# The projection loop of a fused layer: its last tile normalised on another engine, x loaded in eight parts, filler matmuls

## What was changed

- x is loaded in eight parts of eight tiles in place of 16, 16, 16, 8 and 8; the three U factors are loaded by SyncE ahead of x, in place of ScalarE's queue.
- The fourth tile of `xnr` is made by VectorE in one step from x (mean and the product of both reciprocal roots), just before x is overwritten; GpSimd keeps the stores and the stacking of K.
- `xn_ready` counts tiles, not chunks; ScalarE waits for one tile at a time. GpSimd waits only for the first root.
- TensorE runs one filler ahead of the transposes of each chunk from 4 on, into the bank that the transposes will write. It waits for the masks (`const_ready`) before the loop, not behind it.
- Q and K of the second chunk are projected at chunks 9 and 10, not 5 and 6; GpSimd's stacking of its K moves from chunk 10 to 14.
- VectorE runs three chunks ahead in the loop, not four.

```diff
--- before.py
+++ after.py
@@ -308,7 +308,7 @@
         bank = [t_ps[0][:], t_ps[1][:], m_ps[0][:], m_ps[1][:], pv_ps[0][:], pv_ps[1][:], free_ps[0][:], free_ps[1][:]]
         turn_ps, score_ps = bank[4:6], bank[0:2]
 
-        X_PARTS = (16, 16, 16, 8, 8)
+        X_PARTS = (8,) * (tiles // 8)
         X_FROM = [sum(X_PARTS[:k]) for k in range(len(X_PARTS))]
         assert sum(X_PARTS) == tiles
         x_loaded = [s.sem(f"x_loaded{k}") for k in range(len(X_PARTS))]
@@ -320,7 +320,7 @@
         first_ready, diag_cleared = s.sem("first_ready"), s.sem("diag_cleared")
         fold_pe, fold_act, bias_ready = s.sem("fold_pe"), s.sem("fold_act"), s.sem("bias_ready")
         stats_done, ln_step, ln_ready = s.sem("stats_done"), s.sem("ln_step"), s.sem("ln_ready")
-        xn_ready, xnr_act, xnr_pool = s.sem("xn_ready"), s.sem("xnr_act"), s.sem("xnr_pool")
+        xn_ready, xnr_act, xnr_dve = s.sem("xn_ready"), s.sem("xnr_act"), s.sem("xnr_dve")
         xt_turned, xt_ready = s.sem("xt_turned"), s.sem("xt_ready")
         xn_stored, xt_stored = s.sem("xn_stored"), [s.sem(f"xt_stored{k}") for k in range(XB)]
         routed_t, by_expert_ready = s.sem("routed_t"), s.sem("by_expert_ready")
@@ -409,7 +409,7 @@
         HALVES = 2 * UNITS // 2
 
 
-        Q_AT, K_AT, V_AT = (1, 5), (2, 6), 4
+        Q_AT, K_AT, V_AT = (1, 9), (2, 10), 4
         LATE_FOLD = (3, 5, 7)
         COUNT_AT, COUNT_COLS = 5, 56
         STACKS_PER = {3: 3, 4: 3, 5: 3, 6: 3} | {c: 2 for c in range(7, chunks)}
@@ -426,6 +426,8 @@
 
             @block.sync
             def _(sp):
+                for k, n in enumerate("qkv"):
+                    sp.dma_start(u_in[k], w[f"{n}_U"].rearrange("d h r -> d (h r)")).then_inc(qkv_loaded, 16)
                 for k, (first, n) in enumerate(zip(X_FROM, X_PARTS)):
                     sp.dma_start(x_all[:, first:first + n, :], env["x_tiles"][:, first:first + n, :]).then_inc(x_loaded[k], 16)
                 sp.dma_start(out_u, w["out_U"]).then_inc(mats_loaded, 16)
@@ -605,7 +607,7 @@
                                    blank.rearrange("p n d -> p (n d)")).then_inc(zero_filled, 16)
 
                 def store_xn(c):
-                    pool.wait_ge(xn_ready, c + 1)
+                    pool.wait_ge(xn_ready, TPC * (c + 1))
                     pool.dma_start(env["xn_tiles"][:, c * TPC:(c + 1) * TPC, :], x_all[:, c * TPC:(c + 1) * TPC, :]).then_inc(xn_stored, 16)
 
                 def load_weights(k):
@@ -631,13 +633,9 @@
                     for part in range(PARTS):
                         stack_k_part(c, b, part)
 
-                pool.wait_ge(ln_ready, 2)
+                pool.wait_ge(ln_ready, 1)
                 for c in range(chunks):
                     store_xn(c)
-                    if c >= XB:
-                        pool.wait_ge(xt_turned, c - XB + 1)
-                    tile = c * TPC + TPC - 1
-                    pool.tensor_scalar(xnr[c % XB][:, TPC - 1, :], x_all[:, tile, :], rstd2[:, tile:tile + 1], None, ALU.mult).then_inc(xnr_pool, 1)
                     if c == K_AT[0] + 4:
                         stack_k(at(0, 0), 0)
                     if c == K_AT[0] + 5:
@@ -728,8 +726,6 @@
 
                     return a.rearrange("p (a i b e) -> p a i b e", i=LANES, e=DH, a=2)[:, half]
 
-                for k, n in enumerate("qkv"):
-                    act.dma_start(u_in[k], w[f"{n}_U"].rearrange("d h r -> d (h r)")).then_inc(qkv_loaded, 16)
                 act.wait_ge(diag_cleared, 3)
                 for k, n in enumerate("qkv"):
                     by_pair = w[f"{n}_V"].rearrange("(j two) r e -> two r j e", two=2)
@@ -782,11 +778,11 @@
                         act.copy(w2[:].rearrange("p c d -> p (c d)"), bank[3]).then_inc(fold_act, 1)
 
                 def normalise_again(c):
-                    act.wait_ge(xn_ready, c + 1)
                     if c >= XB:
                         act.wait_ge(xt_turned, c - XB + 1)
                     for t in range(TPC - 1):
                         tile = c * TPC + t
+                        act.wait_ge(xn_ready, tile + 1)
                         last = act.activation(xnr[c % XB][:, t, :], x_all[:, tile, :], ACT.Identity, scale=rstd2[:, tile:tile + 1])
                     last.then_inc(xnr_act, 1)
 
@@ -891,7 +887,7 @@
 
                 copy_max(at(0, 0), 0, 0)
                 act.wait_ge(logits_copied, chunks)
-                act.wait_ge(xnr_pool, chunks)
+                act.wait_ge(xnr_dve, chunks)
                 for k in range(XB):
                     act.wait_ge(xt_stored[k], 16 * len(range(2 + (k - 2) % XB, chunks, XB)))
                 step(0, 0)
@@ -958,10 +954,12 @@
                         pe.matmul(bank[:], ident_b[:], mask_ts[:].rearrange("p i s -> p (i s)"), start=True, stop=True)
 
                 def turn(c):
-                    pe.wait_ge(xnr_act, c + 1)
-                    pe.wait_ge(xnr_pool, c + 1)
                     if c >= 2:
                         pe.wait_ge(xt_ready, c - 1)
+                    if c >= 4:
+                        keep_busy(turn_ps[c % 2])
+                    pe.wait_ge(xnr_act, c + 1)
+                    pe.wait_ge(xnr_dve, c + 1)
                     for t in range(TPC):
                         last = pe.transpose(turn_ps[c % 2][:, t * P:(t + 1) * P], xnr[c % XB][:, t, :], ident[:])
                     last.then_inc(xt_turned, 1)
@@ -1176,6 +1174,7 @@
                                 max_unit(at(half, d + ahead), m)
 
                 pe.wait_ge(router_loaded, 16)
+                pe.wait_ge(const_ready, 5)
                 turn(0)
                 turn(1)
                 score(0)
@@ -1204,7 +1203,6 @@
                     if c >= MAX_AT:
                         max_unit(at(0, 0), c - MAX_AT)
 
-                pe.wait_ge(const_ready, 5)
                 for m in range(LOOP_MAX, EARLY):
                     keep_busy(pv_ps[0])
                     max_unit(at(0, 0), m)
@@ -1268,9 +1266,13 @@
                 def normalise_x(c):
                     for t in range(TPC):
                         tile = c * TPC + t
-                        last = dve.tensor_scalar(x_all[:, tile, :], x_all[:, tile, :], mean[:, tile:tile + 1], rstd[:, tile:tile + 1],
-                                                 ALU.subtract, ALU.mult)
-                    last.then_inc(xn_ready, 1)
+                        if t == TPC - 1:
+                            if c >= XB:
+                                dve.wait_ge(xt_turned, c - XB + 1)
+                            dve.tensor_scalar(xnr[c % XB][:, t, :], x_all[:, tile, :], mean[:, tile:tile + 1], both_rstd[:, tile:tile + 1],
+                                              ALU.subtract, ALU.mult).then_inc(xnr_dve, 1)
+                        dve.tensor_scalar(x_all[:, tile, :], x_all[:, tile, :], mean[:, tile:tile + 1], rstd[:, tile:tile + 1],
+                                          ALU.subtract, ALU.mult).then_inc(xn_ready, 1)
 
                 def copy_logits(c):
 
@@ -1304,7 +1306,7 @@
                         dve.wait_ge(route, routed[0])
 
                     dve.wait_ge(logits_copied, chunks)
-                    dve.wait_ge(xnr_pool, chunks)
+                    dve.wait_ge(xnr_dve, chunks)
                     dve.wait_ge(xn_stored, 16 * chunks)
                     dve.wait_ge(first_ready, N_FIRST)
                     for k, rest in enumerate((logits, left)):
@@ -1497,10 +1499,9 @@
                 normalise_x(1)
                 add_biases()
                 normalise_x(2)
-                normalise_x(3)
                 for c in range(chunks):
-                    if c + 4 < chunks:
-                        normalise_x(c + 4)
+                    if c + 3 < chunks:
+                        normalise_x(c + 3)
                     copy_logits(c)
                     if c == LATE_FOLD[-1]:
                         add_mlp_bias()
```

## What the kernel has to compute

```python
xn = _layernorm(x)                                    # first normalisation
# in the attention, 16 heads of 8, low rank 48:
x = _layernorm(xn, ln1_g, ln1_b)                      # normalised again
Q = einsum('bsd,dhr,hre->bhse', x, q_U, q_V) + q_b    # K and V alike, then softmax, out_U, out_V, MLP
# in the experts:
logits = einsum('bsh,he->bse', xn, Wr)                # 9 experts, top 2 of them
out = x + attention(xn) + experts(xn)
```

## The kernel as it stood

| | us |
| --- | --- |
| time, median of 3 runs (lowest, highest) | 1005.05 (1002.71, 1005.29) |
| the profiled execution: its own time | 1001.88 |
| its span in the trace | 1000.1 |

### Its profile

How to read it: one execution, slowest core, us unless ns; L and a number is a source line. 1 busy time by engine, 2 the same in 40 slices (tenths; PEclk the granted TensorE clock), 3 DMA queues, 4 the chain that set the end, 5 groups by cost and what they waited for, 6 DMA issues and landing times. The chain is left out here.

```text
span 1000.1 us, 25249 instructions
## 1 busy us (share of the span) xinstructions
PE 949.5 (95%) x7676; PEld 740.7 (74%) x7710; DVE 693.9 (69%) x3179; ACT 534.2 (53%) x1248; POOL 437.6 (44%) x573
## 2 busy tenths in 40 slices
PE   3679999999999999999999989999999999999997
PEld 3446666666666666666666659999999999989996
DVE  5758989778777777777877845555555554558887
ACT  1662555555555555555555555555555555554442
POOL 9561221345555455445555425444444444430110
PEclk9788999999999999999999999999999999999999
DMA  9385463444554364433433123222222222248874
GB/s 244 116 251 194 179 213 111 137 133 133 152 146 137 107 174 130 139 104 121 131 111 113 42 71 90 65 65 65 65 65 65 65 65 62 75 128 240 231 213 135
DMA packets 135109, 127.12 MB, mean 127 GB/s; under 512 B 17290, under 2 KB 115716, under 8 KB 134980
## 3 DMA queue, kind: packets, MB, share of 16 engines
q1 hardware_dynamic: 111248, 67.76, 24.7%
q0 software_dynamic: 20592, 56.43, 17.6%
q10 hardware_dynamic: 3140, 1.33, 0.6%
HBM read 57.15 MB, written 42.60 MB: 100 GB/s over the span
## 5 line engine op out<-in xcount | busy, mean ns | idle before, releaser
L1439 DVE CUSTOM_DVE_ANT_0 att_masked_st<-att_m_ps,att_mask_st 128x128 bf16<-128x128 f32 (+1 forms) x1024 | 311.1, 353 | 101.5 <-PE att_m_ps L1036 51.7
L850 ACT ACTIVATE att_probs<-att_t_ps 128x512 f32<-128x512 f32 x384 | 228.9, 597 | 206.0 <-PE att_t_ps L1060 182.6
L1682 POOL DMA_INDIRECT y_scratch<-moe_y,moe_row_now x136 | 131.2, 965 | 153.2 <-issue 72.9
L666 POOL DMA_INDIRECT slot_x<-xs,att_slot_now x128 | 127.4, 995 | 153.0 <-PE att_t_ps L1060 130.1
L1930 DVE TENSOR_TENSOR moe_hidden<-moe_gate,moe_up_ps 128x352 f32<-128x352 f32 x136 | 70.9, 521 | 108.3 <-issue 76.6
L1759 PE MATMUL moe_y_ps<-w_down,moe_hidden_t 128*128 (+1 forms) x816 | 114.2, 276 | 1.7 <-issue 1.2
L1857 ACT ACTIVATE moe_gate<-moe_gate_ps 128x352 f32<-128x352 f32 x136 | 63.1, 464 | 94.3 <-PE moe_up_ps L1742 94.3
L1060 PE MATMUL att_t_ps<-att_mask_ts,att_ident_b 128*128 128x256 bf16 (+1 forms) x352 | 110.4, 314 | 0.0
L1759 PEld LDWEIGHTS moe_y_ps<-w_down,moe_hidden_t 128*128 128x128 f32 (+1 forms) x816 | 101.8, 191 | 3.7 <-issue 3.3
L1439 DVE DVE_READ_ACCUMULATOR2_ANT att_row_max<- 128x1 f32 x1024 | 84.3, 82 | 0.0
L1059 PE MATMUL att_t_ps<-att_odd_stack,att_k_stack 97*128 97x512 f32 x192 | 81.0, 424 | 2.2 <-DMA att_odd_stack<-att_neg_max 2.1
(11 more groups left out here) (268 smaller groups left out, 2046.3 us busy)
## 6 DMA issues: line engine op xcount, KB each, us to landing
att_k_stack<-att_qk_parts POOLq DMA_DIRECT2D x96, 128.0 KB
slot_x<-xs POOLq DMA_DIRECT2D x17, 516.0 KB, 3.3
xs<-slot_x SPq DMA_DIRECT2D x34, 258.0 KB
xs<-xn_scratch SPq DMA_DIRECT2D x32, 256.0 KB
mlp_rows<-y_scratch POOLq DMA_DIRECT2D x16, 512.0 KB, 5.6
even_stack<-att_qk_parts SPq DMA_DIRECT2D x192, 32.0 KB
att_odd_stack<-att_qk_parts SPq DMA_DIRECT2D x192, 32.0 KB
xn_scratch<-first_words POOLq DMA_DIRECT2D x16, 256.0 KB, 3.8
```

The costliest lines, as they stand in the source:

```text
L666: pool.indirect_dma_start(env["slot_x"][:], bass.IndirectOffsetOnAxis(ap=slot_now[c.parity][:, col:col + 1], axis=0), xs[c.parity][:, t, k ...
L850: act.activation(probs[:, m % PT, :], t_ps[m % 2][:], ACT.Exp).then_inc(exp_done, 1)
L1439: last = dve.tensor_tensor_reduce(out=masked_st[m % 2][:, part], in0=m_ps[m % 2][:, part], in1=mask_st[:, SEQ - width:], scale=1.0, scalar ...
L1682: pool.indirect_dma_start(env["y_dram"][:], bass.IndirectOffsetOnAxis(ap=row_now[q.parity][:, t:t + 1], axis=0), y[c.parity][:], None).the ...
```

## On the chip

New time over old: 0.9959, so close to no change.

The changed kernel takes 999.22 us (median of 20 runs, 996.65 to 1005.21), the kernel before in the same comparison 1005.17 us (20 runs, 1000.94 to 1008.25). The ratio is 0.9959, with a 95% interval of 0.9946 to 0.9972: 4.1 us less (0.0041 x 1005.17), between 2.8 and 5.4. The two medians lie further apart, 5.95 us; their quotient, 0.9941, is just outside that interval.

The account below looks back on a forecast made before the run. The first 90 us were taken as bound by one chain through four engines, none full. Waits -8.0, clock -1, fillers +1.5, ScalarE and VectorE +2 sum to -5.5 us: 999.5 us, range 995.5 to 1003.

Parts of the forecast that it names:

- The four waits for GpSimd: Projection loop: TensorE's transposes wait for GpSimd's normalised tile; 8.0 us go, except what the next engine takes back.
- what the next engine takes back: Projection loop: 2 us given back, as ScalarE sets the pace next and VectorE has one more tile per chunk.
- ScalarE, busy for 36 of the loop's 42 us: Projection loop: ScalarE's tiles and other copies, about 36 us of 42, set the pace next; 2 us given back.
- The wait of 3.03 us at the start: Loop's first transposes on TensorE wait 3.03 us for GpSimd's normalised tile; counted as removed within the 8.0 us.
- The waits inside the loop: TensorE idle 2.92 us before 66.22 us, 1.03 before 52.08 and alike a chunk later, behind GpSimd's K stacking; to go.
- The fillers in the loop: Projection loop: twelve fillers take 3 us, half inside remaining waits, so cost 1.5; a higher granted clock gains about 1 us.
- The smaller loads of x and the earlier U factors: Before the loop: VectorE begins earlier, U ahead of x costs part; nothing counted, since folding ends only at 31.55 us.
- The rival of the prediction: U delays x's last load some 3 us, fillers and VectorE's tile cost 3 more: 1005 us; within 0.3%: chance 0.18.
- The gain of this stage was to reach the end of the kernel: Behind the projection loop TensorE is over 95% busy, so the 5.5 us gained should reach the end.

## Review

### Why the prediction was right in its sum, and where its steps missed

The time forecast was 999.5 us, and 999.22 was measured; the forecast gain was 5.5 us, the ratio gives 4.1 (2.8 to 5.4), the medians 5.95. The reasons held only in part, and that the sum came out so near is partly luck: in the traces the projection loop ended 0.8 us sooner (76.20 against 76.97), another 1.3 us came from a stretch that was not in the sum, and the rest of the measured gain stands in no trace.

- **The main cause.** The gain is made by two parts together: VectorE makes the fourth tile of each chunk in place of GpSimd, and ScalarE waits for one tile, not for a whole chunk. Put alone into the kernel before, this pair gave a ratio of 0.996 (0.9942 to 0.9979), the whole change 0.9959 (0.9946 to 0.9972). With VectorE's tile but waits per chunk the kernel before took 1005.78 us (1.0017, 0.9996 to 1.0038). The changed kernel with its waits per tile kept and the tile put back on GpSimd took 1007.46 us (1.0037), with ScalarE's waits per chunk put back 1002.8 us (0.9984). All these kernels have VectorE three chunks ahead. The waits per tile alone and the tile alone with four chunks ahead were not run; in the kernel before TensorE waited 0.7 us in all for ScalarE's tiles, so the first should give little, which is argued only.
- **The four waits for GpSimd, 8.0 us, were to go, except what the next engine takes back.** The waits did go. What was mis-sized is what came back: the forecast gave 2 us to ScalarE and VectorE. With VectorE's tile alone they took everything. At the loop's start this was because five VectorE tiles of a chunk now had to end before ScalarE's first began: the first transposes started at 34.34 us in place of 34.58, and ScalarE waited 11.6 us for VectorE in the stage. The prediction never spoke of the waits per tile. They are worth 0.6% in the kernel before with the tile (1.0017 against 0.996) and about 0.25% in the changed kernel (0.9984 against 0.9959, where the intervals just overlap): ScalarE starts at 31.56 us, after the first tile, and the transposes at 32.80.
- **ScalarE, busy for 36 of the loop's 42 us, was to set the pace next.** It did end the transposes' waits next, but not because it was full: in the kernel before it was busy for 28.3 us from 35 to 75 us, after 27.8 (sums of the eight windows of 5 us). The 36 us were too many: 48 x 0.405 + 14 x 0.581 is 27.6, where the two groups' own busy time is 15.9 + 8.1 = 24.0 us, and ScalarE's other copies from 0 to 85 us lie in part ahead of the loop. It waited for VectorE, and each engine's wait was for the other's tile.
- **The wait of 3.03 us at the start** became 1.8 us of gain (34.58 to 32.80), not 3: after GpSimd the tiles of ScalarE end last, and these hang on the reciprocal root, which is ready at the same time as before (VectorE's first tile at 31.12 us, before 31.18).
- **The waits inside the loop, the other 5 us of the 8.0, gave nothing in the changed kernel's trace.** The loop took 43.4 us from first to last transposes, before 42.4. With Q and K of the second chunk at their old places it was 40.5 us (73.26 - 32.80), and with the pair alone 40.9 (73.60 - 32.71). So the new places took the loop's gain away in the traces, by 1.8 us at the first score matmul (86.28 against 84.48); in the times (0.9939 and 0.9959, intervals overlapping) this isn't shown. How the places do it was not settled: TensorE then waits 1.38 us for a stack of Q at 61.02 us and ScalarE 3.3 us for stores of x transposed, both issued by SyncE, but moving the stores to GpSimd made new waits of its own (1011.58 us) and proves nothing on that.
- **The fillers in the loop were to keep the clock up, 1 us gained, at 1.5 us paid.** No run shows either term. Without them the first score matmul came at 86.29 us against 86.28 and the time was 1000.82 us (0.9965, 0.9944 to 0.9985; with them 0.9959, 0.9946 to 0.9972); the granted clock from 60 to 65 us was 0.50 with them and without. The loop's last transpose started 0.3 us sooner without them (75.89 against 76.20).
- **The clock did pay, elsewhere.** The stretch of maxima behind the loop took 11.42 us before at a mean granted clock of 0.70, and 10.08 us after at 1.00, with the same code. With the pair alone it took 10.13 us at 1.00, and in kernels that came to it later 11.68 us (0.60) and 11.87 us (0.58). This 1.3 us is part of what the traces show, and it was not in the sum. What decides the clock there stays open. It is not only how soon the stretch is reached: with the old loads it was reached at 74.80 us, sooner than in the changed kernel (76.20), and took 10.52 us at 0.84. Nor does the clock decide the length alone: with the old places of Q and K it took 11.22 us at 1.00.
- **The smaller loads of x and the earlier U factors were counted as nothing**: right, though not for the reason given, that the folding ends only at 31.55 us. With the old loads the changed kernel took 1000.16 us, ratio 0.9959; the statistics ended at 24.7 us either way, and the U factors' earlier arrival ended the folding 3.3 us sooner (28.24 against 31.55), which the first transposes were not waiting for. The rival of the prediction, U in front delaying x by 3 us, did not happen.
- **The gain of this stage was to reach the end of the kernel**: right on the whole. Over the kernels measured, a first score matmul at 83.7 to 86.3 us went with medians of 999.2 to 1000.8 us, and one at 90.4 or 93.0 us with 1005.8 and 1007.5; the order isn't strict (89.8 us with 1002.8, and 88.4 us before with 1005.2; the earliest of all, 83.7, with 1000.8). A single profiled execution doesn't show it: what lies behind that matmul took between 911.7 and 919.2 us with the same code, and the two traces ended at the same 1000.1 us. Where this scatter arises was not looked into, and of the 4.1 us measured the traces of before and after show 2.1 at that matmul.

### What to carry to other kernels

When a shared piece of work is moved off an engine that others wait for, look at the grain at which its new owner is waited for: here moving the tile alone was worth nothing, because the next engine waited for a whole chunk, and the same move with a wait per tile was worth 4 us (ratio 0.996, 0.9942 to 0.9979). Read a change in an early stage at a mark behind that stage, not at the end of one profiled execution, judge it by the times of many executions, and test fillers by leaving them out: a low granted clock in a stretch doesn't mean that a filler there raises it.

### What the hardware showed that was not expected

- TensorE's granted clock came down to half, 1.2 GHz, from 60 to 65 us in the changed kernel, after it had been busy 4.69 us from 50 to 55 and 3.86 us from 55 to 60, at granted clocks of 1.00 and 0.63. Twelve more bf16 matmuls of 512 columns in the loop changed none of this. The Trainium skill, "TensorE: Matmul & The Clock Gate", section "What's actually happening", calls the throttled state the default one, which activity releases; in these runs the added activity did not release it.
- The same stretch of maxima with fillers took 10.1 us at a granted clock of 1.00 and 11.7 to 11.9 us at 0.58 to 0.60, a difference of 1.6 to 1.8 us. In the kernel before the clock was 1.00 until 80 us and 0.50 from 82 to 86 us; after, it stayed at 1.00. What decided between the two was not found.
- A store of 256 KB of x transposed took 4.0 us from issue to landing before and 4.1 after (medians from 30 to 77 us); with these stores held back behind GpSimd's other waits, the kernel took 12 us more (1011.58 against 999.22) though each store still took 3.9 us in the median.
